# A two-layer CIN tower on one core: GpSimd adds two of five exp rounds, TensorE sums four; `out0` in two pieces, the spreads beside phi rounds

## The chip, the cores and the metric

One core of a Trainium2 chip. The metric is the device time of one execution in microseconds (us), the median of 3 runs.

## The reference, cut to what matters

40 embedding rows per sample (512 samples, 32 wide) give `e` of shape (512, 40, 32). Two "CIN" layers follow, then a small dense top. Everything is float32.

```python
def _cin(inputs, params):                 # inputs (b, f=40, k=32)
    res, outs = inputs, []
    for wq, wk, wv, cw in params:         # two layers
        phi = einsum('bfk,bgk->bkfg', inputs * wk, res * wq)
        alpha = softmax(phi, axis=2)      # over f
        x = alpha * transpose(inputs * wv, (0, 2, 1))[:, :, :, None]
        out = einsum('bkc,cj->bjk', x.reshape(b, k, -1), cw[0])   # j = 200
        outs.append(out); res = out
    return concatenate(outs, axis=1).sum(axis=-1)
```

In layer 0 g runs over 40 fields, in layer 1 over the 200 outputs of layer 0. In layer 1 the `sum over k` is taken ahead of the contraction with `cw1`.

## The kernel before, in words

128 turns, each on a quad of four samples (partition = 4 samples x 32 k). The work of one quad is spread over several turns, so turn t holds layer 1 of quad t, the end of layer 1 of quad t-1, and layer 0 of quads t+1 to t+4. Each engine runs its own hand-written order of one turn (its function `turn`); semaphores tie the engines together, and each engine is strictly in that order.

**Layer 1 on quad t.** The 40 fields are taken in five rounds r = 0 to 4 of 8 fields. A round is: eight phi matmuls (`phi_of`, L775: 32 rows, 128 columns, four row groups of the array) into all four banks of `pF`; one exp of 128x1600 on ScalarE (`exp_1`, L615) into `ex[:, u, :, r]`; and eight matmuls with the 0/1 matrix `sel` (`sums_of`, L756: 128 rows, 32 columns, four column groups) that add the exps over the fields into `pS`. Round r+1 of phi waits for round r's exp, as both use `pF`. The fifth sums round of quad t-1 stands at the start of turn t. Then, for quad t-1: VectorE takes the reciprocal of `pS` (`rec_1`, L482), TensorE spreads it to 128 partitions two samples at a time (`spread_rec`, L811, `pair` 0 and 1), VectorE multiplies `ex` by it for one sample at a time (`norm`, L492, b = 0 to 3; a spread of pair 1 waits for norm 1), and TensorE sums over fields and k with `vsel` (`xsum_of`, L823 and L828, b = 0 to 3).

**Layer 0 on quads ahead.** GpSimd makes `abc` (L357, L358) and the outer product (`make_phi0`, L403) of quad t+4; VectorE guards and shifts it (`ends0`, `low` L519, `guard0`, `shift0`); ScalarE takes the exp of quad t+3 (`exp_0`, L637); VectorE sums and inverts it (`sum_0`, `rec_0` L476); GpSimd scales it twice (`scale_x0`, L393 and L396). `turn_x0` (TensorE, L732) transposes quad t+2 into `pF` at the start of turn t, ScalarE copies it to `x0T`, and 13 matmuls with 128 columns (`out0_of`, L800) contract it with `cw0`, in four groups of 4, 3, 3 and 3 set between the rounds of layer 1. VectorE makes `c1` of it (`make_c`), SyncE stores and reloads it, and ScalarE makes `xphi` (`split_c`) for the next turn.

**GpSimd's turn** is, in this order: `make_abc` and `make_phi0` of t+4 (the latter waits for `turn_x0` of t+2, which frees its buffer), `make_w` of t+1 (L365, L371), `make_as` of t+2 (L379), `make_vsel` of t (L387), in turns 2 to 49 three (even t) or two (odd t) indirect fetches (L343), and `scale_x0` of t+3, which waits for `rec_0`. `turn_x0` of the next turn waits for that `scale_x0`.

**TensorE's turn** is: `z0_of` (L722), `turn_x0`, from t = 34 `turn_step` (L745), sums 4 of t-1, phi 0, from t = 34 `contract` (L788), spread 0, out0 (4), phi 1, sums 0, out0 (3), phi 2, sums 1, xsum 0, out0 (3), phi 3, sums 2, spread 1, xsum 1, out0 (3), phi 4, sums 3, xsum 2, xsum 3. Ahead of turns 18, 34 and 50 a transposition of the next 128 samples (`turn_e`) is put in.

**VectorE's turn**: `rec_1`, `add_z1`, norm 0 and 1, `sum_0`, `rec_0`, `ends0`, `max_a`, `low`, norm 2 and 3, `make_c`, `guard0`, `shift0`.

After turn 129 a last stage contracts the last 128 samples and runs the dense top; it is not touched.

Of the kernel before, what the change touches and what calls it, by code (L numbers as in the profile page):

```python
# [5 lines left out]
ALU = mybir.AluOpType  # L6
# [5 lines left out]
P = 128  # L12
B, F, K, G = 512, 40, 32, 200
NB = P // K
QUADS = B // NB
KH, KL = 2, 16
F8, Q = 8, F // 8
C0 = F * F
ROWS0 = 124
NCH = -(-C0 // ROWS0)  # L20
TAIL0 = C0 - (NCH - 1) * ROWS0
GROUPS = [range(0, 4), range(4, 7), range(7, 10), range(10, NCH)]
CHUNKS = B // P
FJ, FQ = P // K, F * K // P
BLOCKS, WIDE = NB * FJ, F * G // (NB * FJ)
# [9 lines left out]
def counts(n):  # L35

    return not isinstance(n, int) or n > 0


def live(t):  # L40

    return not isinstance(t, int) or 0 <= t < QUADS
# [31 lines left out]
def cin_tower(nc, ids, tables, dense, wa, wq1, wd, cw0, cw1, w1, b1, w2, b2, w3, consts, x_scratch, out):  # L74
    with ExitStack() as ctx:
        def sb(name, shape, dt=F32):
            return ctx.enter_context(nc.sbuf_tensor(name, shape, dt))
# [7 lines left out]
        def dram(name, shape):  # L85
# [15 lines left out]
        sel = sb("sel", [P, KH, K])  # L101
# [14 lines left out]
        abc = sb("abc", [P, 2, 3, F])  # L116
# [1 line left out]
        a_max = sb("a_max", [P, KH])  # L118
        a_m = sb("a_m", [P, KH * F])
        ends = sb("ends", [P, 2])  # L120
        low0 = sb("low0", [P, F])
        wphi = sb("wphi", [P, 2, KH * F * KL])
        vsel = sb("vsel", [P, 2, NB * (KH * Q * K + 1)])
        x0 = sb("x0", [P, 2, C0])
# [6 lines left out]
        u1 = sb("u1", [P, KH * G])  # L131
        xphi = sb("xphi", [P, 2, KH * G])
        ex = sb("ex", [P, 2, NB, Q, KH * G])
        rec1 = sb("rec1", [P, G])
        xsum = sb("xsum", [P, XW])
        xq = sb("xq", [P, XW])
# [25 lines left out]
        pR = psum("pR", [P, 2, 512])  # L162
        pS, pX = pSX[:, 0:G], pSX[:, G:G + XW]
        pZ1 = pO[:, 256:256 + G]
        m0 = pR[:, 0, 2 * G:2 * G + F]

        names = """loaded_idx cw0_turned cw1_turned loaded loaded_top fetched zeroed const_step
            ekf_kept e2_kept rows_stored e_turned e_kept er_loaded ea_loaded abc_made as_made amax_made am_made w_made
            vsel_made phi0_made guard_step phi0_shifted exp0_made sum0_made rec0_made x0_scaled x0_made
            x0_turned x0T_kept out0_made out0_kept z0_made z0_kept c_made c_stored u_loaded xphi_made  # L170
            phi_made exp_made sums_made rec_made rec_spread mult_made x_summed xsum_kept spilled
            step_loaded step_turned step_kept step_made z1_added
            last_turned last_act last_dve last_made last_kept z1_turned z1_kept
            dense_turned dense_kept h1_made h1_kept h2_made h2_kept y_made y_kept y_stored"""
# [166 lines left out]
        def _(pool):  # L341
# [39 lines left out]
            def make_vsel(t, u):  # L381
                if counts(t - 1):
# [4 lines left out]
                pool.tensor_tensor(dst, e_f[:, bass.ds(t * NB, NB), :].unsqueeze(3).to_broadcast([P, NB, n, F8]),  # L387
                                   wm[:].unsqueeze(1).to_broadcast([P, NB, n, F8]), ALU.mult).then_inc(s["vsel_made"], 1)

            def scale_x0(t, u):  # L390
                v = x0[:, u, :].rearrange("p (g f) -> p g f", f=F)
                pool.wait_ge(s["rec0_made"], t + 1)
                pool.tensor_tensor(v, v, rec0[:].unsqueeze(2).to_broadcast([P, F, F]),  # L393
                                   ALU.mult).then_inc(s["x0_scaled"], 1)
                pool.wait_ge(s["x0_scaled"], t + 1)
                pool.tensor_tensor(v, v, abc[:, u, 2, :].unsqueeze(1).to_broadcast([P, F, F]),  # L396
                                   ALU.mult).then_inc(s["x0_made"], 1)
# [19 lines left out]
            def turn(t, u, fetched, chunk):  # L417
                if live(t + 4):
                    make_abc(t + 4, u)
                    make_phi0(t + 4, u)  # L420
                if live(t + 1):
                    make_w(t + 1, 1 - u)
                if live(t + 2):
                    make_as(t + 2)
                if live(t):
                    make_vsel(t, u)
                if fetched is not None:
                    fetch_some(t, u, *fetched)
                if live(t + 3):
                    scale_x0(t + 3, 1 - u)  # L430
# [9 lines left out]
        def _(dve):  # L440
# [75 lines left out]

            def low(t, u):
                dve.wait_ge(s["guard_step"], t * 4 + 2)
                dve.tensor_scalar(low0[:], abc[:, u, 1, :], ends[:, 1:2], None, ALU.mult).then_inc(s["guard_step"], 1)  # L519

            def guard0(t, u):

                dve.wait_ge(s["guard_step"], t * 4 + 3)
                if counts(t):
                    dve.wait_ge(s["phi0_shifted"], t)
                dve.scalar_tensor_tensor(out=m0, in0=abc[:, u, 1, :], scalar=ends[:, 0:1], in1=low0[:],
                                         op0=ALU.mult, op1=ALU.max).then_inc(s["guard_step"], 1)

            def shift0(t, u):
# [6 lines left out]
            def turn(t, u, fetched, chunk):  # L536
                step = chunk is not None and step_of(t)
                if live(t - 1):
                    rec_1(t - 1)
                if step:  # L540
                    add_z1(t, chunk)
                if live(t - 1):
                    norm(t - 1, 1 - u, 0)
                    norm(t - 1, 1 - u, 1)
                if live(t + 3):
                    sum_0(t + 3, 1 - u)
                    rec_0(t + 3)
                if live(t + 4):
                    ends0(t + 4, u)
                if live(t + 2):  # L550
                    max_a(t + 2)
                if live(t + 4):
                    low(t + 4, u)
                if live(t - 1):
                    norm(t - 1, 1 - u, 2)
                    norm(t - 1, 1 - u, 3)
                if live(t + 2):
                    make_c(t + 2)
                if live(t + 4):
                    guard0(t + 4, u)  # L560
                    shift0(t + 4, u)

# [144 lines left out]
        def _(pe):  # L707
# [38 lines left out]
                ins.then_inc(s["step_turned"], 1)  # L746

            def sums_of(t, u, r):
                pe.wait_ge(s["exp_made"], t * 5 + r + 1)
                if r == 0 and counts(t):  # L750
                    pe.wait_ge(s["rec_made"], t)
                if r == Q - 1 and counts(t):
                    pe.wait_ge(s["xsum_kept"], t)
                for h in range(KH):
                    for b in range(NB):
                        ins = pe.matmul(pS[K * b:K * b + K, :], sel[:, h, :], ex[:, u, b, r, h * G:(h + 1) * G],  # L756
                                        start=(r == 0 and h == 0), stop=(r == Q - 1 and h == KH - 1),
                                        skip_group_check=True)
                if r == Q - 1:
                    ins.then_inc(s["sums_made"], 1)  # L760
# [30 lines left out]
            def out0_of(t, g, step):  # L791
                pe.wait_ge(s["x0T_kept"], t + 1)
                if g == 0:
                    if counts(t):
                        pe.wait_ge(s["z0_kept"], t)
                    if step:
                        pe.wait_ge(s["z1_added"], t - 2 - LAG + 2)
                for ch in GROUPS[g]:
                    n = min(ROWS0, C0 - ch * ROWS0)
                    ins = pe.matmul(pO[:, 0:G], x0T[0:n, ch, :], cw0_sb[0:n, ch, :],  # L800
                                    start=(ch == 0), stop=(ch == NCH - 1))
                if g == 3:
                    ins.then_inc(s["out0_made"], 1)

            def spread_rec(t, pair):
# [36 lines left out]
            def turn(t, u, fetched, chunk):  # L842
                step = chunk is not None and step_of(t)
                if live(t + 1):
                    z0_of(t + 1)
                if live(t + 2):
                    turn_x0(t + 2, u)
                if step:
                    turn_step(t)
                if live(t - 1):  # L850
                    sums_of(t - 1, 1 - u, Q - 1)
                if live(t):
                    phi_of(t, u, 0, step)
                if step:
                    contract(t)
                if live(t - 1):
                    spread_rec(t - 1, 0)
                if live(t + 2):
                    out0_of(t + 2, 0, step)
                if live(t):  # L860
                    phi_of(t, u, 1)
                    sums_of(t, u, 0)
                if live(t + 2):
                    out0_of(t + 2, 1, step)
                if live(t):
                    phi_of(t, u, 2)
                    sums_of(t, u, 1)
                if live(t - 1):
                    if not live(t):
                        clear_x()  # L870
                    xsum_of(t - 1, 1 - u, 0)
                if live(t + 2):
                    out0_of(t + 2, 2, step)
                if live(t):
                    phi_of(t, u, 3)
                    sums_of(t, u, 2)
                if live(t - 1):
                    spread_rec(t - 1, 1)
                    xsum_of(t - 1, 1 - u, 1)
                if live(t + 2):  # L880
                    out0_of(t + 2, 3, step)
                if live(t):
                    phi_of(t, u, 4)
                    sums_of(t, u, 3)
                if live(t - 1):
                    xsum_of(t - 1, 1 - u, 2)
                    xsum_of(t - 1, 1 - u, 3)
# [136 lines left out]
```

## Time and profile before

| what | before |
|---|---|
| median of 3 runs | 3074.43 us (3073.6 to 3075.43) |
| the profiled execution | 3074.46 us |
| its span, first to last instruction | 3072.7 us |
| mean granted TensorE clock | 0.987 |

The profile is of one execution. Its page gives busy time by engine (PE is TensorE's matmuls, PEld its weight loads, DVE VectorE, ACT ScalarE, POOL GpSimd, SP SyncE), the chain of work that ended last, and the costliest groups by line. The timeline gives, for each run of like instructions, the start, the time to the end of the last, and in brackets how long the engine was idle before it and who ended that. In a timeline row of TensorE x16 counts instruction records; each float32 matmul here leaves two. Matmuls are pipelined, so a group costs the distance from its start to the start of the next group, not its own length.

### The profile page before, as it was taken

The page shows a single profiled execution, that of the slowest core. Times are in us where ns is not written, and L with a number is a line of the kernel's source. Part 1 is how long each engine was busy: PE and PEld are TensorE (multiplying, and loading weights), DVE is VectorE, ACT ScalarE, POOL GpSimd, SP SyncE. Part 2 cuts the span into 40 slices and gives each one's busy share as a digit, 9 for nine tenths or more (in the row PEclk, how much of TensorE's full clock was granted, in tenths as well). Part 3 has the DMA queues.
Part 4 walks back from the last instruction along what each step waited for, and adds up shares of the span by engine and source line. Part 5 has one row for each costly group of instructions (what it writes and reads, how often), then busy time and mean ns, then how long its engine had stood idle before and what let it go on. Part 6 is the DMA issues. An engine that isn't in the chain of part 4 may idle for free.

```text
span 3072.7 us, 107770 instructions
## 1 busy us (share of the span) xinstructions
PE 2899.2 (94%) x45320; PEld 2182.8 (71%) x45320; DVE 2311.1 (75%) x1919; ACT 1600.2 (52%) x1977; POOL 1902.2 (62%) x1316
## 2 busy tenths in 40 slices
PE   0889999999999999999999999999999999999977
PEld 0667777777777777777777777777777777777745
DVE  2668787788878788787888788787878887888640
ACT  1445555555555555555555555555555555555521
POOL 6667776777767776666666666666666666666400
PEclk9999999999999999999999999999999999999988
DMA  3311110101121111111111111111111111111122
GB/s 84 94 39 31 29 29 26 51 26 33 27 60 45 41 48 39 60 41 43 41 40 46 38 46 36 46 39 43 41 44 42 41 44 39 46 37 46 37 78 86
DMA packets 162308, 138.40 MB, mean 45 GB/s; under 512 B 48217, under 2 KB 160793, under 8 KB 162234
## 3 DMA queue, kind: packets, MB, share of 16 engines
q1 hardware_dynamic: 157114, 134.72, 15.6%
q0 software_dynamic: 5120, 2.63, 0.6%
q8 instruction: 53, 0.87, 0.1%
q14 instruction: 21, 0.17, 0.0%
HBM read 89.46 MB, written 55.52 MB: 47 GB/s over the span
## 4 chain that ended last, share of the span: by engine, by line
PE 87%; POOL 3%; ACT 3%; issue 2%; DVE 2%; SPq 2%; DMA 1%; ACTq 0%; DVEq 0%; POOLq 0%
PE pO L800 21%; PE pF L775 17%; PE pSX L756 14%; PE pSX L823 11%; PE pR L811 7%; PE pF L732 6%; PE pSX L828 3%; PE pO L788 3%; PE pO L722 2%; DVE rec L482 1%; POOL ex L343 1%; ACT xqT L609 1%; PE pF L837 1%; SPq L319 1%; ACT x0T L602 0%
## 5 line engine op out<-in xcount | busy, mean ns | idle before, releaser
L615 ACT ACTIVATE ex<-pF 128x1600 f32<-128x1600 f32 x640 | 966.0, 1509 | 1128.4 <-PE pF L775 1128.2
L492 DVE TENSOR_TENSOR ex<-ex,pR 128x2000 f32<-128x2000 f32 x512 | 1122.6, 2234 | 252.6 <-PE pR L811 252.6
L403 POOL TENSOR_TENSOR x<-abc 128x1600 f32<-128x1600 f32 x128 | 368.4, 2878 | 547.5 <-PE pF L732 547.2
L800 PE MATMUL pO<-cw_sb,x0T 124*128 124x200 f32 (+1 forms) x3328 | 702.8, 350 | 1.3 <-ACT x0T L602 1.3
L775 PE MATMUL pF<-xphi,wphi 32*128 32x200 f32 x10240 | 615.5, 354 | 22.5 <-ACT xqT L609 7.8
L800 PEld LDWEIGHTS pO<-cw_sb,x0T 124*128 124x128 f32 (+1 forms) x3328 | 546.9, 191 | 89.9 <-issue 70.8
L756 PE MATMUL pSX<-ex,sel 128*32 128x200 f32 x10240 | 568.3, 340 | 0.3 <-ACT xsum L633 0.3
L393 POOL TENSOR_TENSOR x<-x,rec 128x1600 f32<-128x1600 f32 x128 | 368.6, 2880 | 316.9 <-DVE rec L476 315.9
L775 PEld LDWEIGHTS pF<-xphi,wphi 32*128 32x128 f32 x10240 | 420.2, 184 | 191.7 <-issue 162.0
L396 POOL TENSOR_TENSOR x<-x,abc 128x1600 f32<-128x1600 f32 x128 | 460.5, 3597 | 10.0
L823 PE MATMUL pSX<-ex,vsel 128*32 128x200 f32 x8192 | 446.0, 336 | 4.7 <-DVE ex L492 4.7
L756 PEld LDWEIGHTS pSX<-ex,sel 128*32 128x32 f32 x10240 | 267.9, 109 | 191.1 <-issue 129.1
L482 DVE RECIPROCAL rec<-pSX 128x200 f32<-128x200 f32 x128 | 180.2, 1408 | 274.6 <-PE pSX L756 274.6
L519 DVE TENSOR_SCALAR low<-abc,ends 128x40 f32<-128x40 f32 x128 | 357.5, 2793 | 0.1
L371 POOL TENSOR_TENSOR wphi<-a_m,mask 128x1280 f32<-128x1280 f32 x128 | 302.7, 2365 | 27.9 <-PE pF L775 10.1
L823 PEld LDWEIGHTS pSX<-ex,vsel 128*32 128x32 f32 x8192 | 242.7, 110 | 97.8 <-issue 30.7
L811 PE MATMUL pR<-rec,spread 32*128 32x200 f32 x2048 | 242.9, 354 | 20.1 <-DVE rec L482 19.7
L732 PE MATMUL pF<-cst,x 128*124 128x128 f32 (+1 forms) x1664 | 214.5, 282 | 29.3 <-POOL x L396 29.3
L469 DVE TENSOR_REDUCE sum<-x 128x40 f32<-128x1600 f32 x128 | 232.1, 1813 | 10.5 <-ACT x L637 10.5
L533 DVE TENSOR_TENSOR x<-x,pR 128x1600 f32<-128x1600 f32 x128 | 233.0, 1821 | 4.9
L811 PEld LDWEIGHTS pR<-rec,spread 32*128 32x128 f32 x2048 | 163.8, 184 | 93.7 <-issue 52.1
L598 ACT COPY x0T<-pF 124x512 f32<-124x512 f32 x384 | 201.3, 594 | 53.2 <-PE pF L732 50.3
(83 smaller groups left out, 2240.3 us busy)
## 6 DMA issues: line engine op xcount, KB each, us to landing
c_rows<-c SPq DMA_DIRECT2D x256, 100.0 KB
u<-c_rows SPq DMA_DIRECT2D x128, 200.0 KB, 2.4
cwq<-cw_b SPq DMA_DIRECT2D x96, 195.3 KB
x_scratch<-xsum SPq DMA_DIRECT2D x128, 125.0 KB, 2.5
xq<-x_scratch SPq DMA_DIRECT2D x96, 125.0 KB
ex<-cw_b SPq DMA_DIRECT2D x32, 195.3 KB
e_rows<-ekf SPq DMA_DIRECT2D x8, 640.0 KB, 3.9
ea<-e_rows SPq DMA_DIRECT2D x128, 40.0 KB, 1.8
```

What stands on the lines that cost most here:

```text
L393: pool.tensor_tensor(v, v, rec0[:].unsqueeze(2).to_broadcast([P, F, F]), ALU.mult).then_inc(s["x0_scaled"], 1)
L396: pool.tensor_tensor(v, v, abc[:, u, 2, :].unsqueeze(1).to_broadcast([P, F, F]), ALU.mult).then_inc(s["x0_made"], 1)
L403: pool.tensor_tensor(x0[:, u, :].rearrange("p (g f) -> p g f", f=F), abc[:, u, 1, :].unsqueeze(2).to_broadcast([P, F, F]), abc[:, u, 0, :] ...
L492: dve.tensor_tensor(ex[:, u, b, :, :], ex[:, u, b, :, :], pR[:, b % 2, 0:KH * G].unsqueeze(1).to_broadcast([P, Q, KH * G]), ALU.mult).then ...
L519: dve.tensor_scalar(low0[:], abc[:, u, 1, :], ends[:, 1:2], None, ALU.mult).then_inc(s["guard_step"], 1)
L615: nc.scalar.activation(ex[:, u, :, r, :], pF[:, :, 0:KH * G], ACT.Exp).then_inc(s["exp_made"], 1)
L732: ins = pe.transpose(pF[0:n, ch // 4, (ch % 4) * P:(ch % 4 + 1) * P], x0[:, u, ch * ROWS0:ch * ROWS0 + n], ident)
L756: ins = pe.matmul(pS[K * b:K * b + K, :], sel[:, h, :], ex[:, u, b, r, h * G:(h + 1) * G], start=(r == 0 and h == 0), stop=(r == Q - 1 and ...
L775: ins = pe.matmul(pF[:, b, h * G:(h + 1) * G], wphi[K * b:K * b + K, u, n:n + P], xphi[K * b:K * b + K, u, h * G:(h + 1) * G], start=True, ...
L800: ins = pe.matmul(pO[:, 0:G], x0T[0:n, ch, :], cw0_sb[0:n, ch, :], start=(ch == 0), stop=(ch == NCH - 1))
L811: ins = pe.matmul(pR[:, b % 2, h * G:(h + 1) * G], spread[K * b:K * b + K, h, :], rec1[K * b:K * b + K, :], start=True, stop=True, skip_gr ...
L823: pe.matmul(pX[K * c:K * c + K, 0:G], w[:, h * Q + c, :], ex[:, u, b, c, h * G:(h + 1) * G], start=False, stop=False, skip_group_check=True)
```

## The change: what it does

1. GpSimd gets `add_pair`: after `make_vsel` it waits for exp round 1 of quad t (and for the fifth sums round of t-1) and writes `pair` = exps of round 0 + exps of round 1, 128x1600.
2. TensorE no longer runs sums 0; sums 1 reads `pair` instead and moves behind sums 3. The first sums round that writes `pS` is now round 2. The rounds are 2, 3, `pair`, 4.
3. out0 goes from four groups (4, 3, 3, 3) to two (7, 6), and spread 0 stands directly ahead of phi 1, spread 1 directly ahead of phi 3, xsum 0 and 1 behind sums 2.
4. VectorE's `low` moves from before norm 2 to behind `make_c`, and its result `low0` from SBUF to PSUM (in `pR`, beside `m0`).

TensorE's turn becomes: z0, turn_x0, turn_step, sums 4 of t-1, phi 0, contract, spread 0, phi 1, out0 (7), phi 2, out0 (6), spread 1, phi 3, sums 2, xsum 0, xsum 1, phi 4, sums 3, sums of `pair`, xsum 2, xsum 3.

```diff
-GROUPS = [range(0, 4), range(4, 7), range(7, 10), range(10, NCH)]
+GROUPS = [range(0, 7), range(7, NCH)]
...
+        pair = sb("pair", [P, NB, KH * G])
...
+        low0 = pR[:, 0, 2 * G + F:2 * G + 2 * F]
...
+            def add_pair(t, u):
+                pool.wait_ge(s["exp_made"], t * 5 + 2)
+                if counts(t):
+                    pool.wait_ge(s["sums_made"], t)
+                pool.tensor_tensor(pair[:], ex[:, u, :, 0, :], ex[:, u, :, 1, :], ALU.add).then_inc(s["pair_made"], 1)
...
                 if live(t):
                     make_vsel(t, u)
+                    add_pair(t, u)
...
             def sums_of(t, u, r):
-                pe.wait_ge(s["exp_made"], t * 5 + r + 1)
-                if r == 0 and counts(t):
+                if r == 1:
+                    pe.wait_ge(s["pair_made"], t + 1)
+                else:
+                    pe.wait_ge(s["exp_made"], t * 5 + r + 1)
+                if r == 2 and counts(t):
                     pe.wait_ge(s["rec_made"], t)
...
-                        ins = pe.matmul(pS[K * b:K * b + K, :], sel[:, h, :], ex[:, u, b, r, h * G:(h + 1) * G],
-                                        start=(r == 0 and h == 0), stop=(r == Q - 1 and h == KH - 1),
+                        src = pair[:, b, h * G:(h + 1) * G] if r == 1 else ex[:, u, b, r, h * G:(h + 1) * G]
+                        ins = pe.matmul(pS[K * b:K * b + K, :], sel[:, h, :], src,
+                                        start=(r == 2 and h == 0), stop=(r == Q - 1 and h == KH - 1),
```

## Rows read from the trace of the kernel before

**Rows 1.** The page, part 4: the chain that ended last, by engine.
```profile
PE 87%; POOL 3%; ACT 3%; issue 2%; DVE 2%; SPq 2%; DMA 1%; ACTq 0%; DVEq 0%; POOLq 0%
```
**Rows 2.** Windows: stretch, its us, busy us of each engine, clock; turns 4-17, 50-125.
```profile
204.86:509.50 304.64, 295.11 (x4867) 221.68 (x4860) 249.10 (x197) 171.94 (x212) 224.28 (x159) 1.00 0.11 29
...
1231.27:2919.38 1688.11, 1678.86 (x26828) 1270.78 (x26828) 1352.69 (x1128) 926.89 (x1138) 1028.06 (x678) 1.00 0.15 43
```
**Rows 3.** Timeline, TensorE's rows of one turn without fetches (start, us, operation).
```profile
1520.31 1.62 PE L732 MATMUL pF<-cst,x 128*124 128x128 f32 x13
...
1524.88 0.95 PE L811 MATMUL pR<-rec,spread 32*128 32x200 f32 x8
...
1525.76 1.62 PE L800 MATMUL pO<-cw_sb,x0T 124*128 124x200 f32 x8
...
1527.31 0.96 PE L775 MATMUL pF<-xphi,wphi 32*128 32x200 f32 x16
...
1528.20 0.88 PE L756 MATMUL pSX<-ex,sel 128*32 128x200 f32 x16
...
1529.02 1.28 PE L800 MATMUL pO<-cw_sb,x0T 124*128 124x200 f32 x6
...
1530.23 0.96 PE L775 MATMUL pF<-xphi,wphi 32*128 32x200 f32 x16
...
1539.67 0.88 PE L756 MATMUL pSX<-ex,sel 128*32 128x200 f32 x16
...
1540.37 0.86 PE L823 MATMUL pSX<-ex,vsel 128*32 128x200 f32 x16
...
1541.23 0.86 PE L823 MATMUL pSX<-ex,vsel 128*32 128x200 f32 x16
...
1542.19 0.52 PE L722 MATMUL pO<-cst,out 128*100 128x4 f32 x4
```
**Rows 4.** Timeline, the same turn: ScalarE's first exp and four GpSimd rows.
```profile
1522.09 2.88 POOL L403 TENSOR_TENSOR x<-abc 128x1600 f32<-128x1600 f32 x1 [4.56 <-PE pF L732]
...
1524.27 1.53 ACT L615 ACTIVATE ex<-pF 128x1600 f32<-128x1600 f32 x1
...
1528.03 0.82 POOL L387 TENSOR_TENSOR vsel<-e_f,wm 128x320 f32<-128x320 f32 x1
...
1532.51 2.88 POOL L393 TENSOR_TENSOR x<-x,rec 128x1600 f32<-128x1600 f32 x1 [3.67 <-DVE rec L476]
...
1535.47 3.60 POOL L396 TENSOR_TENSOR x<-x,abc 128x1600 f32<-128x1600 f32 x1
```
**Rows 5.** Lines: groups of instructions, busy us, mean ns of one, idle before.
```profile
L492 DVE TENSOR_TENSOR ex<-ex,pR 128x2000 f32<-128x2000 f32 x512 | 1122.6, 2234 | 252.6 <-PE pR L811 252.6
...
L396 POOL TENSOR_TENSOR x<-x,abc 128x1600 f32<-128x1600 f32 x128 | 460.5, 3597 | 10.0
...
L393 POOL TENSOR_TENSOR x<-x,rec 128x1600 f32<-128x1600 f32 x128 | 368.6, 2880 | 316.9 <-DVE rec L476 315.9
...
L519 DVE TENSOR_SCALAR low<-abc,ends 128x40 f32<-128x40 f32 x128 | 357.5, 2793 | 0.1
```
**Rows 6.** Timeline, GpSimd in a turn with three fetches, and one fetch.
```profile
424.26 2.88 POOL L403 TENSOR_TENSOR x<-abc 128x1600 f32<-128x1600 f32 x1 [4.47 <-PE pF L732]
...
434.59 2.89 POOL L393 TENSOR_TENSOR x<-x,rec 128x1600 f32<-128x1600 f32 x1
...
454.11 0.94 POOL L343 DMA_INDIRECT stage<-tbl_dram,idx  x1 [0.30 <-issue]
```
**Rows 7.** Timeline, TensorE behind two idle times of one length (turns 34 and 50).
```profile
869.02 0.83 PE L722 MATMUL pO<-cst,out 128*100 128x4 f32 x4 [2.68 <-ACT e_f L584]
869.71 3.01 PE L732 MATMUL pF<-cst,x 128*124 128x128 f32 x13
...
1231.27 0.51 PE L722 MATMUL pO<-cst,out 128*100 128x4 f32 x4 [2.71 <-ACT e_f L584]
1231.64 1.61 PE L732 MATMUL pF<-cst,x 128*124 128x128 f32 x13
```

More of the change, by code:

```diff
@@ L120, in cin_tower @@
         ends = sb("ends", [P, 2])
-        low0 = sb("low0", [P, F])
         wphi = sb("wphi", [P, 2, KH * F * KL])
@@ L170, in cin_tower @@
             x0_turned x0T_kept out0_made out0_kept z0_made z0_kept c_made c_stored u_loaded xphi_made
-            phi_made exp_made sums_made rec_made rec_spread mult_made x_summed xsum_kept spilled
+            phi_made exp_made pair_made sums_made rec_made rec_spread mult_made x_summed xsum_kept spilled
             step_loaded step_turned step_kept step_made z1_added
@@ L518, in low @@
                 dve.wait_ge(s["guard_step"], t * 4 + 2)
-                dve.tensor_scalar(low0[:], abc[:, u, 1, :], ends[:, 1:2], None, ALU.mult).then_inc(s["guard_step"], 1)
+                dve.tensor_scalar(low0, abc[:, u, 1, :], ends[:, 1:2], None, ALU.mult).then_inc(s["guard_step"], 1)
             def guard0(t, u):
@@ L525, in guard0 @@
                     dve.wait_ge(s["phi0_shifted"], t)
-                dve.scalar_tensor_tensor(out=m0, in0=abc[:, u, 1, :], scalar=ends[:, 0:1], in1=low0[:],
+                dve.scalar_tensor_tensor(out=m0, in0=abc[:, u, 1, :], scalar=ends[:, 0:1], in1=low0,
                                          op0=ALU.mult, op1=ALU.max).then_inc(s["guard_step"], 1)
@@ L551, in turn @@
                     max_a(t + 2)
-                if live(t + 4):
-                    low(t + 4, u)
                 if live(t - 1):
@@ L559, in turn @@
                 if live(t + 4):
+                    low(t + 4, u)
                     guard0(t + 4, u)
@@ L801, in out0_of @@
                                     start=(ch == 0), stop=(ch == NCH - 1))
-                if g == 3:
+                if g == 1:
                     ins.then_inc(s["out0_made"], 1)
@@ L857, in turn @@
                     spread_rec(t - 1, 0)
+                if live(t):
+                    phi_of(t, u, 1)
                 if live(t + 2):
@@ L860, in turn @@
                 if live(t):
[L861 to L865, printed above, removed]
                     phi_of(t, u, 2)
-                    sums_of(t, u, 1)
                 if live(t - 1):
@@ L870, in turn @@
                         clear_x()
-                    xsum_of(t - 1, 1 - u, 0)
                 if live(t + 2):
-                    out0_of(t + 2, 2, step)
+                    out0_of(t + 2, 1, step)
+                if live(t - 1):
+                    spread_rec(t - 1, 1)
                 if live(t):
@@ L877, in turn @@
                 if live(t - 1):
-                    spread_rec(t - 1, 1)
+                    xsum_of(t - 1, 1 - u, 0)
                     xsum_of(t - 1, 1 - u, 1)
-                if live(t + 2):
-                    out0_of(t + 2, 3, step)
                 if live(t):
@@ L884, in turn @@
                     sums_of(t, u, 3)
+                    sums_of(t, u, 1)
                 if live(t - 1):
```

## The prediction

> **What bounds the kernel now.** I read the chain that ended last first: 87% of the span is TensorE's matmuls and GpSimd holds 3% [rows 1]. Next the windows by stretch: the 76 turns 50 to 125 take 1688.11 us, 22.21 each, with TensorE busy for 1678.86 of them at granted clock 1.00, the 2.4 GHz level; GpSimd is busy for 1028.06, 13.5 a turn. Turns 4 to 17, which also fetch, take 304.64 us, 21.76 each, and there GpSimd is busy 16.0 a turn [rows 2]. So a turn is TensorE's own list of groups, and every 0.1 us off that list is worth some 8 us in the 76 turns alone, as long as nobody else becomes the bound. The timeline of one turn shows the price of each group: the reader should take the distance between starts [rows 3]. The same turn shows GpSimd waiting twice, 4.56 us for `turn_x0` and 3.67 us for `rec_0` [rows 4]; this idle time is what the added operation has to fit into.
>
> **Prices of TensorE's groups** [rows 3]. Four out0 matmuls 1.55, three 1.21, so one is 0.34 and the handover behind a group 0.19. A phi round 0.89. A sums round 0.82 when out0 follows, 0.70 when xsum, of its own shape, follows. Spread 0.88 with out0 behind it. An xsum 0.86 before another, 0.96 before something else. From the first out0 group (1525.76) to the next `z0` (1542.19) is 16.43; these prices give 1.55 + 3 x 1.21 + 4 x 0.89 + 2 x 0.82 + 2 x 0.70 + 0.88 + 3 x 0.96 + 0.86 = 16.40, so the list is complete.
>
> **The change on TensorE.** The same stretch afterwards: four phi 3.56; out0 7 x 0.34 + 0.19 = 2.57 and 6 x 0.34 + 0.19 = 2.23; three sums rounds, all beside column-shaped groups, 3 x 0.70 = 2.10; xsums 2 x 0.86 + 2 x 0.96 = 3.64; spread 1, now ahead of a phi round of the same 32x128 shape, between 0.69 (0.88 less the handover of 0.19) and 0.88. No row shows that neighbourhood unhindered; I take 0.69, since sums shows that a neighbour of its own shape saves the handover. Sum 14.79, a gain of 1.61 a turn: 0.94 the sums round, 0.38 out0, the rest handovers. Against it stands one new wait: phi 1 comes right behind spread 0 and needs the first exp, which ends at 1524.27 + 1.53 = 1525.80 [rows 4], where out0 used to start at 1525.76 [rows 3]. With the handover I charge 0.1 (bounds 0.05 and 0.2). Net 1.51 (bounds 1.2 and 1.55), so a turn of 20.70. In 76 turns: 115 us.
>
> **The moved waits.** Spread 1 waits for norm 1; it comes 1.00 + 0.89 + 2.57 + 0.89 + 2.23 = 7.58 after the start of spread 0, and spread 0 and two norms need 0.95 + 2 x 2.23 = 5.4 [rows 3, 5]. xsum 3 comes 7.25 behind spread 1 and needs the same 5.4. Both are covered, by 1.8 to 2.2. out0 ends earlier, so `make_c`, SyncE's stores and reload and `z0` get more room, not less.
>
> **`low`.** It takes 2.79 us for 40 elements [rows 5], about one GpSimd operation of 2.88: it looks held until that ends. From PSUM it may not be; behind `make_c` it could at worst be held once more, to the end of `scale_x0`. I cost it at nothing: norm 2 is set by spread 1, and `shift0`'s result is used by ScalarE only after the next `turn_x0`. If it were held and that cover gone, exp 0 would be late by up to a microsecond.
>
> **The added operation.** L396 multiplies two operands of 1600 elements read element by element, 3.60 us; L393, with one operand repeated along the row, 2.88 [rows 5]. The add reads two full operands, so I take 3.60; 2.88 is the lower bound, and its upper bound, since it shares `ex` with ScalarE and VectorE, is left to a rival. In a turn without fetches it starts when `vsel` ends, 1528.85 (exp round 1 is ready at about 1528.4), and ends at 1532.45, just as `rec_0` would have released `scale_x0` anyway (1532.51) [rows 4]. So `scale_x0` is not delayed: it ends 18.8 us after `turn_x0` started (1520.31 to 1539.07 [rows 3, 4]), 1.8 before the new turn needs it. TensorE asks for the pair at about 1538.2, 5.7 after it is made. Behind TensorE's wait are xsum 2 and 3 and the next turn; behind GpSimd's wait for the exp are the fetches, `scale_x0` and the next `abc`.
>
> In turns 2 to 49 the fetches stand between the add and `scale_x0`, and the idle time is gone. The loop from `turn_x0` to the next one is then 1.78 (1520.31 to 1522.09 [rows 3, 4]) + 10.33 (`make_phi0` to the end of three fetches, without a wait [rows 6]) + 3.60 + 6.56 (`scale_x0` [rows 4]) + 0.1 for a handover (a choice) = 22.37; with two fetches 1.24 less [rows 6], 21.13; mean 21.75. TensorE's list would be 20.3 to 20.7. So GpSimd sets these turns: against 21.76 the 32 turns 2 to 33 gain nothing, and the 16 turns 34 to 49 gain 22.21 - 21.75 = 0.46 each, 7 us (22.21 taken from turns 50 to 125). The prologue gets one more 3.60 in GpSimd's chain and earlier stores of `c1`: 0, within 4 either way. Turns 126 and 127 have no out0 and wait for exps; one sums round each, 2 us.
>
> **Sum.** 115 + 7 + 2 = 124 us off. The profiled execution took 3074.46, its span 3072.7 and 1.8 around it; the median of the runs is 3074.43, the same. So 2950, with 2938 to 2975 by the bounds of spread and wait.
>
> **The rivals.**
> *GpSimd does not bind the fetching turns* (0.15). With 2.88 for the add the loop is 21.03, and 0.72 x 48 = 35 more is gained: 2915. For it: two of GpSimd's three 1600-element forms cost that. Against: those have a repeated operand [rows 5].
> *The clock falls at the new waits* (0.13). In a three-fetch turn TensorE now idles 1.7 to 2.1 us ahead of `turn_x0`. Behind an idle time of 2.68 `turn_x0` took 3.01, the 1.2 GHz level, behind one of 2.71 it took 1.61 [rows 7]; so the fall is possible and not certain. In 24 such turns, 1.40 more in the loop each: 34 us, 2984. The Trainium skill, "TensorE: Matmul & The Clock Gate", section "HAM oscillation — how this bites in real kernels", says that a wait inside a loop can throttle the array again at every pass; by that rule the time is this rival's, and rows 7 agree with it in one of two cases.
> *Slower: the add is stretched* (0.04). It is GpSimd's only read of `ex`, which ScalarE and VectorE write meanwhile. Each microsecond above 3.60 costs 48 us in the fetching turns, and above 5.4 (the 1.8 of slack) 76 us more in the others; from 5.7 on the kernel is slower than before, and at twice the price it takes 48 x 3.6 + 76 x 1.8 - 124 = 185 us more, 3260. Against it: the mean of L396 over 128 turns beside busy engines is a plain 3.60 [rows 5].
> *The freed time comes back as waits* (0.04): phi rounds wait for ScalarE or spread 1 for norms, 3070 to 3075. For it: the wait ahead of phi 1. Against: the 1.8 to 2.2 of cover above.
>
> **Chances and range.** The forecast has 0.64. The range 2912 to 2980 holds it, the first rival and the lower part of the second, some 0.85. What a measurement of this kernel can tell from no change is about 0.2%, 6 us: faster 0.92, same 0.04 (the last rival), slower 0.04.
>
> **What would show it.** Right: turns 50 to 125 near 20.7 us with TensorE still busy throughout; `turn_x0` waiting for L396 in turns 2 to 49 and nowhere else, those turns near 21.75, alternately 22.4 and 21.1; the add at 3.60; a short wait for the exp ahead of phi 1. Wrong: a row of TensorE waiting for the pair, for norms or for exp rounds 1 to 4 in the long stretch; fetching turns at 20.7; `turn_x0` at 3.0 again and again; an add well off 3.60.

## The result and the profile after

| | before | after |
|---|---|---|
| median of the runs, us | 3074.01 | 2957.89 (2954.96 to 2966.72, 4 runs) |
| ratio, 95% interval | | 0.9626 (0.9606 to 0.9647) |
| span of the profiled execution, us | 3072.7 | 2964.9 |
| start of `z0` in turn 2 | 147.25 | 149.43 |
| turns 2 to 49, us | 1084.0 | 1086.9 |
| turns 50 to 125, us (one turn) | 1688.1 (22.21) | 1573.0 (20.70) |
| from turn 126 to the end, us | 153.3 | 155.6 |

The lower four rows are taken from the first row of `z0` in turns 2, 50 and 126 of the timelines, so they hold for the profiled execution, and that one is the slowest of the four: 2966.72, 8.8 above the median. In it the whole gain is in turns 50 to 125 (the long turns below), 115 us; turns 2 to 49 (the fetching turns) gain nothing.

The page of the changed kernel, part 1 and part 4 (against [rows 1], where TensorE held 87% of the chain and GpSimd 3%):

```profile
PE 2726.2 (92%) x43272; PEld 2169.7 (73%) x43272; DVE 1984.3 (67%) x1919; ACT 1593.7 (54%) x1977; POOL 2354.0 (79%) x1444
...
PE 54%; POOL 27%; issue 8%; ACT 6%; SPq 2%; DMA 1%; DVE 1%; ACTq 0%; POOLq 0%; DVEq 0%
```

GpSimd now holds 27% of the chain. Where it does shows in the windows of the changed kernel over the stretches of [rows 2] (turns 4 to 17 and 50 to 125; columns as there):

```profile
208.00:515.60 307.60, 280.18 (x4642) 222.69 (x4634) 211.83 (x196) 171.38 (x210) 273.91 (x176) 0.98 0.11 29
1236.33:2809.28 1572.95, 1557.97 (x25613) 1251.98 (x25613) 1170.58 (x1128) 920.40 (x1138) 1295.84 (x754) 1.00 0.16 46
```

In the long stretch TensorE is busy for 1558 of 1573 us, as before. In the fetching stretch its share falls from 295 of 305 to 280 of 308, GpSimd is busy for 274, and the granted clock is 0.98 where it was 1.00.

One turn of the long stretch, TensorE's rows of the timeline (against [rows 3]):

```profile
1409.10 0.95 PE L823 MATMUL pR<-rec,spread 32*128 32x200 f32 x8
1410.16 0.96 PE L787 MATMUL pF<-xphi,wphi 32*128 32x200 f32 x16
1411.05 2.64 PE L812 MATMUL pO<-cw_sb,x0T 124*128 124x200 f32 x14
1413.62 0.96 PE L787 MATMUL pF<-xphi,wphi 32*128 32x200 f32 x16
1414.51 2.30 PE L812 MATMUL pO<-cw_sb,x0T 124*128 124x200 f32 x12
1416.74 0.44 PE L823 MATMUL pR<-rec,spread 32*128 32x200 f32 x2
1416.76 0.44 PE L787 MATMUL pF<-xphi,wphi 32*128 32x200 f32 x2
...
1418.29 0.89 PE L768 MATMUL pSX<-ex,sel 128*32 128x200 f32 x16
...
1421.70 0.88 PE L768 MATMUL pSX<-ex,sel 128*32 128x200 f32 x16
1422.40 0.86 PE L768 MATMUL pSX<-pair,sel 128*32 128x200 f32 x16
1423.08 0.86 PE L835 MATMUL pSX<-ex,vsel 128*32 128x200 f32 x16
```

Distances: out0 2.57 and 2.23, sums 0.70 each, spread 0 to phi 1 1.06, spread 1 and phi 3 together 1.55 (1416.74 to 1418.29), their matmuls mingled in the rows. GpSimd in the same turn (against [rows 4]):

```profile
1406.38 2.88 POOL L410 TENSOR_TENSOR x<-abc 128x1600 f32<-128x1600 f32 x1 [2.98 <-PE pF L739]
...
1413.02 3.60 POOL L395 TENSOR_TENSOR pair<-ex 128x1600 f32<-128x1600 f32 x1
1416.72 2.88 POOL L400 TENSOR_TENSOR x<-x,rec 128x1600 f32<-128x1600 f32 x1
1419.68 3.61 POOL L403 TENSOR_TENSOR x<-x,abc 128x1600 f32<-128x1600 f32 x1
```

The add fills the hole in which GpSimd used to wait 3.67 for `rec_0`. In the fetching turns there is no hole; the transposes of four turns one after the other:

```profile
318.37 1.63 PE L739 MATMUL pF<-cst,x 128*124 128x128 f32 x13 [1.73 <-POOL x L403]
...
339.42 1.63 PE L739 MATMUL pF<-cst,x 128*124 128x128 f32 x13 [0.51 <-POOL x L403]
...
361.71 2.87 PE L739 MATMUL pF<-cst,x 128*124 128x128 f32 x13 [1.74 <-POOL x L403]
...
384.02 1.63 PE L739 MATMUL pF<-cst,x 128*124 128x128 f32 x13 [0.49 <-POOL x L403]
```

TensorE waits for GpSimd's second scaling in most of these turns: up to turn 33 some 1.7 us behind three fetches and 0.5 behind two, from turn 34 on 1.5 and 0.25. A loop is the distance from one turn's transposes to the next one's. From 318.37 a two-fetch loop takes 21.05; from 361.71, where the transposes ran at about half speed, 22.31. Of the 23 long waits behind three fetches in turns 5 to 49, 13 were followed by transposes of 2.0 us or more, 8 of them of 2.49 to 3.03.

### The profile page after: what moved, and what is told of

Its sections match the earlier page's. It is cut to its first block, busy times and chain, and to the rows that moved or that the text cites. A ratio compares the mean times of both kernels' runs of the same rounds, so it can differ in the third digit from the quotient of the medians.

```text
span 2964.9 us, 104003 instructions
## 1 busy us (share of the span) xinstructions
PE 2726.2 (92%) x43272; PEld 2169.7 (73%) x43272; DVE 1984.3 (67%) x1919; ACT 1593.7 (54%) x1977; POOL 2354.0 (79%) x1444
## 4 chain that ended last, share of the span: by engine, by line
PE 54%; POOL 27%; issue 8%; ACT 6%; SPq 2%; DMA 1%; DVE 1%; ACTq 0%; POOLq 0%; DVEq 0%
PE pO L812 13%; PE pF L787 12%; PE pSX L835 7%; PE pSX L768 7%; POOL x L403 6%; POOL pair L395 5%; PE pF L739 5%; POOL x L400 5%; POOL x L410 4%; POOL stage L344 4%; PE pR L823 3%; ACT ex L622 2%; PE pSX L840 2%; ACT x L644 1%; PE pO L800 1%
## 5 line engine op out<-in xcount | busy, mean ns | idle before, releaser
L787 PE MATMUL pF<-xphi,wphi 32*128 32x200 f32 x10240 | 702.3, 357 | 38.8 <-ACT ex L622 18.4
L812 PE MATMUL pO<-cw_sb,x0T 124*128 124x200 f32 (+1 forms) x3328 | 634.6, 342 | 1.3 <-ACT x0T L609 1.3
L787 PEld LDWEIGHTS pF<-xphi,wphi 32*128 32x128 f32 x10240 | 489.2, 186 | 166.7 <-issue 74.4
L812 PEld LDWEIGHTS pO<-cw_sb,x0T 124*128 124x128 f32 (+1 forms) x3328 | 556.2, 191 | 62.4 <-issue 60.3
L395 POOL TENSOR_TENSOR pair<-ex 128x1600 f32<-128x1600 f32 x128 | 460.5, 3597 | 29.0 <-ACT ex L622 29.0
L768 PE MATMUL pSX<-ex,sel 128*32 128x200 f32 x6144 | 351.8, 348 | 0.3 <-ACT xsum L640 0.3
L739 PE MATMUL pF<-cst,x 128*124 128x128 f32 (+1 forms) x1664 | 228.9, 293 | 78.3 <-POOL x L403 77.8
L739 PEld LDWEIGHTS pF<-cst,x 128*124 128x124 f32 (+1 forms) x1664 | 201.2, 151 | 82.6 <-issue 74.8
L768 PEld LDWEIGHTS pSX<-ex,sel 128*32 128x32 f32 x6144 | 163.9, 111 | 115.9 <-issue 71.5
```

The source lines that it names most:

```text
L395: pool.tensor_tensor(pair[:], ex[:, u, :, 0, :], ex[:, u, :, 1, :], ALU.add).then_inc(s["pair_made"], 1)
L739: ins = pe.transpose(pF[0:n, ch // 4, (ch % 4) * P:(ch % 4 + 1) * P], x0[:, u, ch * ROWS0:ch * ROWS0 + n], ident)
L768: ins = pe.matmul(pS[K * b:K * b + K, :], sel[:, h, :], src, start=(r == 2 and h == 0), stop=(r == Q - 1 and h == KH - 1), skip_group_chec ...
L787: ins = pe.matmul(pF[:, b, h * G:(h + 1) * G], wphi[K * b:K * b + K, u, n:n + P], xphi[K * b:K * b + K, u, h * G:(h + 1) * G], start=True, ...
```

## Experiments

The theory: TensorE's list of groups sets a turn, with GpSimd's loop from transposes to transposes beside it, which has 1.8 us of room without fetches and none with them; and the long waits cost clock. All runs together, from the starts of `z0` and the medians (the kernel before ran beside each, at 3073.8 to 3074.1). The last three columns are of the profiled execution, which can lie above the median: 2966.7 for the change, 2949.3 with filler matmuls, 2895.3 with the add on VectorE.

| kernel | median, us | turns 2 to 49 | one turn of 50 to 125 | turn 126 to the end |
|---|---|---|---|---|
| before | 3074.0 | 1084.0 | 22.21 | 153.3 |
| the change | 2957.9 | 1086.9 | 20.70 | 155.6 |
| order only | 2977.0 | 1042.0 | 21.33 | 161.4 |
| add only | 3114.9 | 1113.3 | 22.24 | 160.4 |
| add from turn 50 on | 2918.5 | 1042.1 | 20.66 | 154.8 |
| change with filler matmuls | 2945.5 | 1068.3 | 20.68 | 158.4 |
| add on VectorE | 2888.1 | 1012.0 | 20.70 | 158.7 |
| `low0` in SBUF | 2956.4 | 1075.8 | 20.68 | 157.7 |
| add twice | 3303.0 | 1299.8 | 22.26 | 157.6 |

### Order only

```diff
                     make_vsel(t, u)
-                    add_pair(t, u)
...
                     sums_of(t, u, 3)
+                    sums_of(t, u, 0)
                     sums_of(t, u, 1)
```

(`sums_of` reads `ex` for round 1 again.)

> The changed kernel without GpSimd's add: TensorE sums all five rounds (2, 3, 0, 1, then 4), in the new order, with out0 in two pieces and the spreads beside phi. Theory (TensorE's list sets the turn, and GpSimd only where it fetches): a turn of the long stretch 50 to 125 is 20.67 + 0.68 = 21.35, so 0.86 less than before in 76 turns, 65 us; in turns 2 to 49 GpSimd has its idle time back and does not bind, so they gain too, 0.5 in 32 turns and 0.86 in 16, 30 us: 2979 in all, only some 20 above the full change. Rival (the add is what frees the time, the new order alone only moves waits): 3050 to 3075, with TensorE waiting for exps or norms in its rows.

Measured 2976.96, ratio 0.9683 (0.9668 to 0.9697); a long turn 21.33. `z0` in turns 2, 50 and 126:

```profile
150.12 0.52 PE L728 MATMUL pO<-cst,out 128*100 128x4 f32 x4
...
1192.13 0.51 PE L728 MATMUL pO<-cst,out 128*100 128x4 f32 x4 [2.68 <-ACT e_f L590]
...
2813.48 0.52 PE L728 MATMUL pO<-cst,out 128*100 128x4 f32 x4
```

So the new order alone gives 97 of the 116 us: 67 in the long turns and 42 in the fetching turns, less 11 ahead of turn 2 and from turn 126 on. (The order here includes `low` at its new place; what each part of it gives was not measured apart.) The add takes another 0.63 off each long turn, 48 us, and 6 from turn 126 on, and in the profiled execution gives 45 back in turns 2 to 49 (1042.0 against 1086.9); between the medians 19 are left.

### Add only

```diff
-GROUPS = [range(0, 7), range(7, NCH)]
+GROUPS = [range(0, 4), range(4, 7), range(7, 10), range(10, NCH)]
```

TensorE's turn from spread 0 to phi 4, without its `if live` lines:

```python
    spread_rec(t - 1, 0)
    out0_of(t + 2, 0, step)
    phi_of(t, u, 1)
    out0_of(t + 2, 1, step)
    phi_of(t, u, 2)
    out0_of(t + 2, 2, step)
    phi_of(t, u, 3)
    sums_of(t, u, 2)
    xsum_of(t - 1, 1 - u, 0)
    spread_rec(t - 1, 1)
    xsum_of(t - 1, 1 - u, 1)
    out0_of(t + 2, 3, step)
    phi_of(t, u, 4)
    ...
```

> GpSimd's add and four sums rounds, but out0 in its four groups (4, 3, 3, 3) and the spreads not beside phi. Theory: a phi round starts no sooner than 2.58 after the one before it (0.89 and 0.1 of handover, exp 1.51, handover); without a sums round between them phi 1 and phi 2, and phi 2 and phi 3, stand only 0.89 + 1.21 = 2.10 apart, so TensorE waits 0.48 twice and gives back the 0.94 that the list got shorter: turns 50 to 125 at 22.2 as before; with fetches GpSimd's three-fetch loop of 22.3 binds every second turn, so 3075 to 3095, no gain or a small loss. Rival (parts add up): 0.94 in 76 turns is 71 us, about 3000.

Measured 3114.91, ratio 1.0126 (1.0111 to 1.0142): 1.3% slower than before, and slower than expected. The timeline, TensorE in a long turn and GpSimd in a fetching one:

```profile
1517.43 1.28 PE L812 MATMUL pO<-cw_sb,x0T 124*128 124x200 f32 x6
1519.12 0.96 PE L787 MATMUL pF<-xphi,wphi 32*128 32x200 f32 x16 [0.41 <-ACT ex L622]
...
419.85 3.59 POOL L395 TENSOR_TENSOR pair<-ex 128x1600 f32<-128x1600 f32 x1 [0.66 <-ACT ex L622]
```

The long turns came out as expected: 22.24, with phi waiting for the exp twice. What I had left out is that phi 1 stands behind out0 in this order, so the add itself waits for exp round 1: 0.66 in most turns up to 33, 1.1 to 1.2 from turn 34 on. The loops grow with it, up to turn 17 to 23.04 and 21.82, where the change has 22.29 and 21.06; turns 2 to 49 took 29 us more than before. The last turns and the last stage took 7 more, and their cause is open. The two halves of the change do not add up: the add makes room on TensorE that only longer pieces between phi rounds can use.

### Add from turn 50 on

```diff
+def paired(fetched, chunk):
+    return fetched is None and chunk is not None
...
-                    add_pair(t, u)
+                    if paired(fetched, chunk):
+                        add_pair(t, u)
...
                     sums_of(t, u, 3)
-                    sums_of(t, u, 1)
+                    if not paired(fetched, chunk):
+                        sums_of(t, u, 0)
+                    sums_of(t, u, 1, paired(fetched, chunk))
```

(`sums_of` reads `pair` only where its new last argument says so.)

> The changed kernel with the add only from turn 50 on; in turns 2 to 49, where GpSimd also fetches, TensorE sums five rounds in the new order. Theory (GpSimd binds the fetching turns and the add costs there more than it saves): turns 2 to 49 as in the order-only kernel, 30 us less than before, turns 50 to 125 at 20.67, 117 us less: 2925, and TensorE's waits for the second scaling and the half-speed transposes behind them are gone. Rival (the fetching turns are held by something else): 2950 to 2960 as the full change.

Measured 2918.5, ratio 0.9494 (0.9479 to 0.9508). It has the fetching turns of the one kernel (1042.1) and the long turns of the other (20.66); the fetching turns are where the add costs. In turns 2 to 49 half-speed transposes are left only in turns 18 and 34, where the kernel before has them too.

### Filler matmuls in the long waits

```diff
+            def fill(t):
+                pe.wait_ge(s["exp_made"], t * 5)
+                for ch in range(3):
+                    pe.matmul(pF[:, 0, 0:G], x0T[0:ROWS0, ch, :], cw0_sb[0:ROWS0, ch, :], start=True, stop=True,
+                              skip_group_check=True)
...
+                if fetched is not None and u == 1:
+                    fill(t)
                 if live(t + 2):
                     turn_x0(t + 2, u)
```

> The changed kernel with three full-width matmuls, whose result is never used, ahead of the transposes in every odd turn from 3 to 49, where TensorE idles 1.74 us (they take 1.2 of it). Theory (the clock falls to the 1.2 GHz level behind some of these idle times, and the transposes, at 2.1 to 3.0 in place of 1.6, then lengthen GpSimd's loop): no such transposes, TensorE still waits for GpSimd, the granted clock up to about 0.985, and the time at the lower end of the changed kernel's or below it: 2944 to 2954, with executions closer together. Rival (the fall costs nothing, or the spread between executions is from elsewhere): 2955 to 2967 as the changed kernel.

Measured 2945.53, ratio 0.9581 (0.9568 to 0.9595), executions from 2944.46 to 2949.33. Timeline:

```profile
358.41 1.26 PE L747 MATMUL pF<-cw_sb,x0T 124*128 124x200 f32 x6
360.28 1.63 PE L739 MATMUL pF<-cst,x 128*124 128x128 f32 x13 [0.61 <-POOL x L403]
...
381.34 1.63 PE L739 MATMUL pF<-cst,x 128*124 128x128 f32 x13 [0.52 <-POOL x L403]
...
403.62 1.63 PE L739 MATMUL pF<-cst,x 128*124 128x128 f32 x13 [0.61 <-POOL x L403]
```

Three matmuls more per two turns, and the kernel is 12 us faster, its interval below that of the change without them. TensorE still waits for GpSimd, the transposes behind the filler stay at 1.63 from turn 5 on, and the loops are 21.06 and 22.28, as in the change where no slow transposes stand in them. So some 12 us of the change's time is the fall to the 1.2 GHz level behind the waits; its spread between executions, 11.8 us against 4.9 here, fits that, but only one execution of each was profiled. The Trainium skill, "TensorE: Matmul & The Clock Gate", section "HAM oscillation — how this bites in real kernels", says that waits inside a loop can throttle the array again at every pass. Its own case has longer waits than these; here it happened behind 13 of 23 waits of 1.3 to 1.75 us.

### Add on VectorE

```diff
                     make_vsel(t, u)
-                    add_pair(t, u)
...
+            def add_pair(t, u):
+                dve.wait_ge(s["exp_made"], t * 5 + 2)
+                if counts(t):
+                    dve.wait_ge(s["sums_made"], t)
+                dve.tensor_tensor(pair[:], ex[:, u, :, 0, :], ex[:, u, :, 1, :], ALU.add).then_inc(s["pair_made"], 1)
...
                     norm(t - 1, 1 - u, 1)
+                if live(t):
+                    add_pair(t, u)
```

> The changed kernel with the add on VectorE, between norm 1 and sum_0, and none on GpSimd. Theory (GpSimd binds only through the add in the fetching turns, and VectorE, idle some 5 us a turn, has room): VectorE's add takes about 1.8; GpSimd's second scaling starts up to 1.8 later than without any add, which its idle time ahead of the transposes covers; all turns run at TensorE's list, 20.4 to 20.7: 2885 to 2900. Rival (a VectorE operation with two SBUF operands is held while GpSimd runs, as low was for 2.79): the add takes up to 4 to 5, rec_0 and the scaling come late, TensorE waits ahead of the transposes in most turns: 2940 or more.

Measured 2888.06, ratio 0.9394 (0.9381 to 0.9406), the fastest kernel here, 6.1% under the one before. The add's group in the lines:

```profile
L501 DVE TENSOR_TENSOR pair<-ex 128x1600 f32<-128x1600 f32 x128 | 233.2, 1822 | 14.0 <-ACT ex L623 14.0
```

and the timeline of a fetching turn:

```profile
417.26 0.98 POOL L344 DMA_INDIRECT stage<-tbl_dram,idx  x1
418.10 1.82 DVE L501 TENSOR_TENSOR pair<-ex 128x1600 f32<-128x1600 f32 x1
418.55 2.18 POOL L344 DMA_INDIRECT stage<-tbl_dram,idx  x1 [0.31 <-issue]
421.03 0.95 POOL L344 DMA_INDIRECT stage<-tbl_dram,idx  x1 [0.30 <-issue]
```

The add takes 1.82, half of GpSimd's 3.60, and turns 2 to 49 fall to 1012.0, with a turn every 20.39 in the first of them. From turn 4 on TensorE never waits for GpSimd, so its own list sets the turns; in turns 3 to 33 that includes a wait of 0.56 for `rec_1` and one of 0.28 for an exp in most turns, which no run here took out. The rival, an add held by GpSimd, could not be told here, since GpSimd ran no arithmetic beside the add. What grew is the fetches: 38 of 120 took 1.4 to 2.6, 29 of them 2.2, in place of 0.95. All 38 began while the add ran and ended 0.8 to 0.9 behind its end; those that began ahead of the add, or with it, kept their 0.95, but for one. There was room for it. The Trainium skill, "GPSIMD Engine Reference", section "Engine selection", wants elementwise adds on VectorE, as about twice as fast; this pair of runs agrees, 1.82 against 3.60.

### `low0` back in SBUF

```diff
+        low0_t = sb("low0", [P, F])
+        low0 = low0_t[:]
...
-        low0 = pR[:, 0, 2 * G + F:2 * G + 2 * F]
```

> The changed kernel with low0 back in SBUF, at its new place behind make_c. Theory (low lies beside other work, so its cost is nothing): low takes up to 3.6 again in the rows, held by GpSimd's scaling, and the time is the changed kernel's, 2950 to 2967. Rival (held, it delays shift0, then the exp of the outer product and with it exp round 0 behind it on ScalarE, for which phi 1 waits): 0.5 us or more in every turn, above 3000.

Measured 2956.43, ratio 0.9625 (0.961 to 0.964): the change's time. Timeline of a fetching turn:

```profile
422.00 3.62 POOL L404 TENSOR_TENSOR x<-x,abc 128x1600 f32<-128x1600 f32 x1
422.13 3.53 DVE L528 TENSOR_SCALAR low<-abc,ends 128x40 f32<-128x40 f32 x1
```

It ends with GpSimd's operation, 3.53 us for 40 elements; so do 126 of the 128 in this run, 0.03 to 0.07 behind the end of a GpSimd operation and 0.65 to 3.58 long. With its result in PSUM the same operation takes 0.25; its group in the lines of the change:

```profile
L527 DVE TENSOR_SCALAR pR<-abc,ends 128x40 f32<-128x40 f32 x128 | 32.4, 253 | 0.1
```

The time is the same with either, so `low` costs the changed kernel nothing, held or not.

### Add twice

```diff
+        pair2 = sb("pair2", [P, NB, KH * G])
...
             def add_pair(t, u):
...
+                if counts(t):
+                    pool.wait_ge(s["pair_two"], t)
+                pool.tensor_tensor(pair2[:], ex[:, u, :, 0, :], ex[:, u, :, 1, :], ALU.add).then_inc(s["pair_two"], 1)
                 pool.tensor_tensor(pair[:], ex[:, u, :, 0, :], ex[:, u, :, 1, :], ALU.add).then_inc(s["pair_made"], 1)
```

> The changed kernel with the add run twice on GpSimd, first into a tile that nobody reads. Theory (GpSimd's loop from transposes to transposes has 1.8 us of room in turns without fetches and none with them): 3.6 more in each of the 48 fetching turns and some 1.7 in the 76 others, now bound by GpSimd at 22.4: 2958 + 173 + 129 = 3260. Rival (the loop has more room than the rows said, or the fetching turns are bound elsewhere): under 3150.

Measured 3303.03, ratio 1.0744 (1.0725 to 1.0764). TensorE's transposes in three fetching turns and in a long turn:

```profile
402.16 3.03 PE L743 MATMUL pF<-cst,x 128*124 128x128 f32 x13 [5.49 <-POOL x L407]
...
428.15 3.03 PE L743 MATMUL pF<-cst,x 128*124 128x128 f32 x13 [4.26 <-POOL x L407]
...
455.35 3.03 PE L743 MATMUL pF<-cst,x 128*124 128x128 f32 x13 [4.88 <-POOL x L407]
...
1519.76 1.63 PE L743 MATMUL pF<-cst,x 128*124 128x128 f32 x13 [1.44 <-POOL x L407]
```

The long turns are bound by GpSimd at 22.26, 1.56 more for 3.60 of work, so the room in its loop was 2.0 (forecast 1.8). The fetching turns took 213 more than in the change, not 173. With waits of 3.6 to 5.5, 45 of the 48 transposes ran at about half speed, 2.9 to 3.03. The loops shown, 25.99 and 27.20, are 4.9 longer than the filler kernel's 21.06 and 22.28: 3.60 for the add and 1.40 for the slower transposes, less 0.1. 45 x 1.40 = 63 on top of 173, less the 19 that the fall had already cost in the change (1086.9 against 1068.3 with filler), is 217, near the 213.

## Why the prediction was right

**Direction and size.** Forecast 2950, measured 2957.9, 124 and 116 us off. The 115 of the long turns is not luck, as it came out term by term. The other terms together were forecast as 9 off and came out as 7 on in the profiled execution (3 in the fetching turns, 2 from turn 126 on, 2 ahead of turn 2), and as 1 off between the medians.

**TensorE's list.** A long turn was forecast at 20.70 and is 20.70; 115 us in 76 turns. The prices of out0 (2.57, 2.23) and sums (0.70) are those in the rows. Spread 1 with phi 3 was put at 0.69 + 0.89 = 1.58 and took 1.55. The new wait ahead of phi 1 is there: 1.06 from spread 0 to phi 1, 1.00 forecast.

**The add.** 3.60 forecast, 3597 ns in its group, and never a reason for TensorE to wait in the long stretch. The room of 1.8 is 2.0.

**GpSimd binds the fetching turns.** Right: order only and add from turn 50 on both have them at 1042, the change at 1086.9. The loops were put at 22.37 and 21.13, 21.75 in the mean; free of clock falls they are 22.28 and 21.06 in the filler run's transposes, 21.67.

**What was mis-sized.** The clock. It stood as a rival of its own, 34 us in 24 turns, and transposes at 3.0 "again and again" stood among the signs of being wrong; that sign is there in part. In the profiled execution the clock fell in 13 of 23 turns and not always for the whole group, and the filler run puts it at 12 us. The term "turns 2 to 49: 7 us off" has the right sign without the fall and is too small (1068.3 against 1084.0, 16 off: 5 in turns 2 to 33, where none was forecast, and 11 in turns 34 to 49); with the fall it came out as 3 us on in the profiled execution. The term for the last two turns, 2 off, was wrong in sign: turns 126 and 127 took 19.31 and 19.82 in place of 17.46 and 17.34, 4.3 more, and what follows them 2.0 less. Phi 2 of turn 126 before, and phi 2 and spread 1 of that turn after:

```profile
2926.13 0.96 PE L775 MATMUL pF<-xphi,wphi 32*128 32x200 f32 x16 [0.81 <-ACT ex L615]
...
2816.02 1.69 PE L787 MATMUL pF<-xphi,wphi 32*128 32x200 f32 x16 [1.62 <-ACT ex L622]
2818.15 1.70 PE L823 MATMUL pR<-rec,spread 32*128 32x200 f32 x8 [0.44 <-DVE ex L500]
```

Without out0 phi 2 waits for its exp, 1.62 where it was 0.81: the sums round that is gone had only filled that wait. Spread 1, now ahead of phi 3, waits for a norm, and the matmuls behind these waits run at half speed in part.

**What the prediction did not see.** That the add is worth so little here. The order alone gives 97 of 116 us, and in the profiled execution most of the add's 48 in the long turns is spent again while GpSimd fetches. The prediction priced both halves together and never asked what the order alone would take; the first experiment's expectation, from the same prices, said 2979.

## What to carry to other kernels

Price an engine's list group by group, with the handover that its neighbour causes: here the new order, with fewer pieces and like tile shapes side by side, gave 97 us, the removed sums round 19 more. Before work is moved to an engine with idle time, look for the stretches in which it has none, and take the move out of those, which was worth 39 us here, or give it to an engine that has room in all of them, which was worth 70. And TensorE's waits can have a second price, the clock behind them: some useless matmuls bought 12 us of it back.

## What the runs showed of the hardware that I had not expected

Three unused matmuls in each second fetching turn make the kernel 12 us faster. An indirect fetch on GpSimd that begins while VectorE adds two SBUF operands takes 2.18 in place of 0.95. A VectorE operation on 40 elements with its tensors in SBUF lasts until the GpSimd operation beside it ends, 3.53 in the turn shown, and takes 0.25 when its result goes to PSUM. Matmuls of the spread (two row groups) and of phi (four) mingle in the rows, and the two groups together take 1.55, where the prices before were 0.88 and 0.89.
